# Second cross attention: where the shift turns, row sums and the third ring event stand between the score groups

**Trace summary.** The page is one execution under the profiler, slowest core; times in us unless marked ns, Lnnn a source line. Parts: engine busy times, 40 slices in busy tenths (PEclk is TensorE's granted clock), DMA queues, the critical chain, the costliest instruction groups (busy, mean ns, idle before and its releaser), DMA issues.

```text
span 3600.6 us, 54265 instructions
## 1 busy us (share of the span) xinstructions
PE 3230.0 (90%) x21028; PEld 1042.1 (29%) x21028; DVE 2737.4 (76%) x3420; ACT 1936.0 (54%) x2235; POOL 1629.5 (45%) x1055
## 2 busy tenths in 40 slices
PE   7988888888888889986999999999999999999993
PEld 3411111111111353332333333333333333333332
DVE  5589999999996546767777777777777777777636
ACT  4457777777778745442444444444444444444441
POOL 4210000000000205772667777777777777777770
PEclk8689999999999989998999999999999999999996
DMA  1010000000000000000000000000000000000000
GB/s 59 1 39 1 1 1 1 1 1 1 1 1 1 22 14 1 0 0 12 1 1 1 1 1 1 1 1 1 1 1 1 1 1 1 1 1 1 1 1 6
DMA packets 8046, 16.72 MB, mean 5 GB/s; under 512 B 993, under 2 KB 4322, under 8 KB 7682
## 3 DMA queue, kind: packets, MB, share of 16 engines
q1 hardware_dynamic: 7810, 13.49, 1.1%
HBM read 12.97 MB, written 0.52 MB: 4 GB/s over the span
## 4 chain that ended last, share of the span: by engine, by line
PE 72%; DVE 19%; issue 5%; ACT 2%; POOL 1%; DMA 0%; SPq 0%; DVEq 0%; POOLq 0%; ACTq 0%
PE ps_o L420 30%; PE ps_s L420 26%; PE ps_m L420 12%; DVE mpart L954 6%; DVE arena_a L1118 5%; PE ps_t L420 4%; DVE mpart L956 2%; DVE mx L1050 1%; ACT probs L1307 1%; ACT arena_b L1307 1%; DVE ps_t L1140 1%; DVE recip L1155 1%; DVE arena_b L1042 0%; POOL arena_d L1565 0%; POOL arena_e L349 0%
## 5 line engine op out<-in xcount | busy, mean ns | idle before, releaser
L1118 DVE TENSOR_REDUCE arena_a<-ps_m 128x2 f32<-128x988 f32 x798 | 942.6, 1181 | 373.5 <-PE ps_m L420 370.4
L1457 ACT ACTIVATE probs<-ps_s 128x1024 f32<-128x1024 f32 x408 | 404.8, 1022 | 613.8 <-PE ps_s L420 613.8
L954 DVE TENSOR_REDUCE mpart<-ps_m 128x2 f32<-128x988 f32 x551 | 649.8, 1179 | 66.1 <-PE ps_m L420 33.8
L420 PE MATMUL ps_s<-arena_b,arena_c 64*128 64x512 f16 x4896 | 663.4, 377 | 0.0
L1457 ACT ACTIVATE arena_a<-ps_s 128x1024 f32<-128x1024 f32 x408 | 404.8, 1021 | 332.7 <-PE ps_s L420 332.7
L1307 ACT ACTIVATE probs<-ps_s 128x1024 f32<-128x1024 f32 x408 | 401.6, 1023 | 145.8 <-PE ps_s L420 144.7
L1307 ACT ACTIVATE arena_b<-ps_s 128x1024 f32<-128x1024 f32 x408 | 400.1, 1022 | 82.6 <-PE ps_s L420 81.8
L1530 POOL MEMSET shift_rows<- 128x512 f16 x1 | 0.5, 524 | 907.0 <-DVE arena_b L952 907.0
L420 PE MATMUL ps_o<-probs,arena_a 128*64 128x512 f32 x1632 | 410.2, 609 | 0.0
L956 DVE TENSOR_REDUCE mpart<-ps_t 128x1 f32<-128x494 f32 x553 | 368.2, 666 | 52.0 <-PE ps_m L420 17.9
L420 PE MATMUL ps_o<-arena_a 128*64 128x512 f32 x1632 | 401.1, 600 | 0.0
(11 more groups left out here) (251 smaller groups left out, 3432.1 us busy)
## 6 DMA issues: line engine op xcount, KB each, us to landing
arena_c<-in_ctx_t SPq DMA_DIRECT2D x4, 816.0 KB, 7.4
arena_e<-in_wq_s SPq DMA_DIRECT2D x1, 1024.0 KB, 4.8
arena_d<-in_qw SPq DMA_DIRECT2D x1, 576.0 KB, 4.8
x<-in_x SPq DMA_DIRECT2D x1, 512.0 KB, 4.2
arena_e<-in_wff SPq DMA_DIRECT2D x1, 512.0 KB, 5.6
arena_d<-in_wo_s SPq DMA_DIRECT2D x1, 512.0 KB, 4.1
arena_d<-in_wq_c SPq DMA_DIRECT2D x1, 512.0 KB, 3.4
arena_d<-in_wo_c SPq DMA_DIRECT2D x1, 512.0 KB, 4.3
```

Of the source, the lines that this page charges most:

```text
L420: return pe.matmul(o, l, r, start=start, stop=stop, skip_group_check=True)
L954: dve.tensor_reduce(mpart0[:, b % 2, i:i + 2], max_pair0, AX.X, ALU.max).then_inc(sem("m0_free"), 1)
L1118: dve.tensor_reduce(mpart1[:, h % 2, 2 * p:2 * p + 2], pair1(e)[:, :, 0:MW], AX.X, ALU.max).then_inc(sem("m1_free"), 1)
L1457: act.activation(probs1[n % NSLOT1], ps_s[:, n % 2, :], ACT.Exp).then_inc(sem("p1_exp"), 1)
```

**Old kernel.**

- time, median of 3 (lowest to highest): 3598.87 us (3597.88 to 3604.14)
- profiled execution: its time, its span: 3602.44 us, 3600.6 us
- TensorE busy over the span: 3230.0 us (90%)
- VectorE, ScalarE, GpSimd busy: 76%, 54%, 45%
- 2200 to 2600 us: TensorE, VectorE, ScalarE, GpSimd busy: 384.17, 311.71, 182.36, 293.65 us of 400
- granted clock, 1850 to 3400 us: 1.00
- one exponential of 128x1024 (ScalarE): 1022 ns
- one maximum reduction of 128x988 (VectorE): 1181 ns
- one addition of 128x512 on VectorE: 695 ns

**Task.**

```python
c = layer_norm(context, ctx_gamma)
q = (xq @ W_q).reshape(B, N, HEADS, DIM_HEAD).transpose(0, 2, 1, 3) * SCALE
kv = c @ W_kv
k, v = (kv[..., :DIM_HEAD], kv[..., DIM_HEAD:])
sim = jnp.einsum('bhid,bjd->bhij', q, k)
attn = jax.nn.softmax(sim, axis=-1)
out = jnp.einsum('bhij,bjd->bhid', attn, v)
```

**Modification.** The turn of a head falls due one step later. Turns and sums are dealt out only to points 1 and 2; point 0 takes a maximum or nothing. The event of point 0 moves from between the two score groups into the second group, behind four of its eight matmuls. ScalarE no longer reads the ring at point 0. The order on VectorE is written as before.

```diff
--- before.py
+++ after.py
@@ -117,7 +117,7 @@
 def ring_events1():
 
     events = [(max_due1(PER1 * h + p), "max", h, p) for h in range(H) for p in range(PER1)]
-    events += [(max_due1(PER1 * h + PER1 - 1) + 1 if h else 0, "turn", h, 0) for h in range(H)]
+    events += [(max_due1(PER1 * h + PER1 - 1) + 2 if h else 0, "turn", h, 0) for h in range(H)]
     events += [(KT * (h + 1) + SUMS1, "sums", h, 0) for h in range(H)]
     return sorted(events, key=lambda e: e[0])
 
@@ -132,7 +132,7 @@
     for n in range(0, KTS1, 2):
         at[n, 0] = at[n, 1] = at[n, 2] = -1
         for point, due in ((0, n + 0.5), (1, n + 1), (2, n + 2)):
-            if EVENTS1[min(e + (point == 0), len(EVENTS1) - 1)][0] <= due:
+            if EVENTS1[min(e + (point == 0), len(EVENTS1) - 1)][0] <= due and (point or EVENTS1[e][1] == "max"):
                 at[n, point] = e
                 e += 1
     assert e == len(EVENTS1) - 1, e
@@ -805,7 +805,7 @@
                 else:
                     sums1(h)
 
-            def scores1(n):
+            def scores1(n, ring=-1):
 
                 h, kt = divmod(n, KT)
                 if kt == 0:
@@ -815,6 +815,8 @@
                     pe.wait_ge(sem("p1_exp"), n - 1)
                 ks = slice(kt * P, (kt + 1) * P)
                 for i in range(4):
+                    if i == 2 and ring >= 0:
+                        ring_event1(ring)
                     for f in range(2):
                         r = slice(64 * f, 64 * f + 64)
                         k = (k_one[r, kt // (KT - 1), :], k1[r, ks], k1[r, ks], k2[r, ks])[i]
@@ -850,9 +852,7 @@
 
             for n in range(0, KTS1, 2):
                 scores1(n)
-                if RING1[n, 0] >= 0:
-                    ring_event1(RING1[n, 0])
-                scores1(n + 1)
+                scores1(n + 1, RING1[n, 0])
                 if RING1[n, 1] >= 0:
                     ring_event1(RING1[n, 1])
                 for m in PVS1[n]:
@@ -1472,8 +1472,6 @@
             for n in range(0, KTS1, 2):
                 exp1(n)
                 exp1(n + 1)
-                if RING1[n, 0] >= 0:
-                    read_ring1(RING1[n, 0])
                 if RING1[n, 1] >= 0:
                     read_ring1(RING1[n, 1])
                 for m in PVS1[n]:
```

**Estimate beforehand.** TensorE was taken to bound the stage, waiting only where a ring event needs the single ring tile back. 24 us gone less 9 us come back is net 15: 3598.9 - 15 = 3584 us, range 3574 to 3594.

**Outcome.** Run time went down by 0.63%.

Over 19 runs each, the changed kernel took 3586.1 us (median; 3571.32 to 3604.49) and the kernel before 3604.14 us: a ratio of 0.9937, 95% interval 0.992 to 0.9955, so 16 to 29 us less. The profiled execution took 3575.97 us, its span 3574.2 us.

The account below looks back on a forecast made before the run.

Parts of the forecast that it names:

- The v rounds hide the reading behind point 1, and ScalarE is free behind point 2: ScalarE's reading of turns and sums: moved off point 0, it no longer costs the next event its 1.6 us wait.
- Moving the third event half a group down gives nothing: Between chained maximum events on TensorE: the stall shifts to the following event, its sum staying 1.1 us per pair.
- 15 turns and sums x 1.6 us = 24 us gone: At point 0, one event per head, 15 or so, stops making point 1's event wait 1.6 us: 24 us gone.
- A maximum takes its place, and its pair stalls 1.1 us instead of 0.5: 9 us come back: In pairs whose third event becomes a maximum, the stall grows by 0.6 us, 15 times: 9 us come back.
- The way to the other side: VectorE, 4.95 us of work against a 4.2 us pair, loses 2 us per displaced pair: 3607 us; chance of slower 0.05.

**Why the prediction was right.**

**The cause.** The kernel became 0.63% faster (ratio 0.9937, 0.992 to 0.9955; 3604.14 to 3586.1 us) because no turn or sums event stands between the two score groups of a step pair (point 0) any more. There, ScalarE had the second exponential of the pair ahead of the reading, so TensorE's next event waited 1.6 us for the single ring tile, 14 times. This is shown from two sides. With only the dealing changed (turns and sums at points 1 and 2) and the event of point 0 left between the score groups, the stage (first to last score group) took 1759.1 us, as with the whole change (1759.3; before 1777.6). With nothing changed but ScalarE reading ahead of the second exponential it took 1752.8.

**"The v rounds hide the reading behind point 1, and ScalarE is free behind point 2."** This held: no wait for a reading was left between 2000 and 3400 us, where 19.4 us had been.

**"Moving the third event half a group down gives nothing."** This held for the maxima. With the event of point 0 put inside the second score group and nothing else changed, the ratio was 0.9988 (0.996 to 1.0017), and pairs of three maxima kept their length: two waits of 0.42 us become one of 0.85. What it did save, and the prediction did not name, is 0.42 us ahead of each turn or sums (5.7 us in the stage), because the wait behind those hung on the exponential and not on the event that had moved. It is of no use once they have left point 0; beside the new dealing the place adds nothing.

**"15 turns and sums x 1.6 us = 24 us gone."** The place of the wait was right and its price a little low. There are 14, and each wait was worth 1.78 us: that is what a pair lost when the reading alone was moved. Together they are 24.9 us. The idle time in a wait's row is counted from the modelled end of the last matmul, 0.38 us behind its start, while in a running stream the next ones start 0.22 us behind. A wait of 1.61 us therefore keeps the next matmul 1.61 + 0.38 - 0.22 = 1.77 us later than it would have been. The Trainium skill, page "TensorE: Matmul & The Clock Gate", section "Single matmul latency", gives (398 + 512) / 2.4 = 379 ns for one bf16 matmul of 512 columns over the whole array. The trace's 377 ns, for 64 rows of f16, agrees. Under "Back-to-back issue gap" the same page of the Trainium skill gives 216 ns from start to start for isolated matmuls, and about 131 ns each in a sustained stream. The trace has two 64-row matmuls starting 3 to 4 ns apart and the next two 0.22 us behind them, so it agrees with the 216 ns only if two such matmuls are counted as one.

**"A maximum takes its place, and its pair stalls 1.1 us instead of 0.5: 9 us come back."** The step was right and its size too large. Once its reading is not waited for, a turn or sums as third event made a step pair 0.96 us longer, from its first score group to the next pair's (5.07 against 4.11 us for a turn, 5.72 against 4.77 for sums); a third maximum makes it 1.40 us longer (5.52 against 4.12). The difference is 0.44 us and not 0.6, and 14 times that is 6.2 us. So 24.9 - 6.2 = 18.7 us net by the lengths of pairs, 18.3 in the stage, where the forecast had 24 - 9 = 15. The medians differ by 18.0, and the interval of the ratio, 16 to 29 us, begins just above the forecast gain. That the forecast's 3584 us stands so near 3586.1 is in part luck: it set out from 3598.9 us, while the kernel before took 3604.1 in these runs, 5 us more, and the gain was forecast 3 us too small.

**The way to the other side, "VectorE falls behind in the displaced pairs",** did not happen. In the place looked at, in the kernel after, VectorE sat idle ahead of each of the three reductions, and did its additions behind the third:

```profile
2285.02 1.19 DVE L1118 TENSOR_REDUCE arena_a<-ps_m 128x2 f32<-128x988 f32 x1 [2.97 <-PE ps_m L420]
2286.69 1.19 DVE L1118 TENSOR_REDUCE arena_a<-ps_m 128x2 f32<-128x988 f32 x1 [0.48 <-PE ps_m L420]
2288.36 1.19 DVE L1118 TENSOR_REDUCE arena_a<-ps_m 128x2 f32<-128x988 f32 x1 [0.48 <-PE ps_m L420]
2289.47 1.49 DVE L1140 TENSOR_TENSOR ps_t<-ps_t,arena_a 128x512 f32<-128x512 f32 x2
```

The pair in front holds a turn or sums, which VectorE need not reduce, and that gives the 2.97 us. It is not needed for the short pair: six three-maxima pairs of the first head, with a plain pair in front, took 5.52 us too. What does make VectorE late is more work between two reductions. In the kernel before, in one of the seven pairs of 6.07 us:

```profile
2211.06 1.18 DVE L1118 TENSOR_REDUCE arena_a<-ps_m 128x2 f32<-128x988 f32 x1
2212.15 0.94 DVE L1155 RECIPROCAL recip<-arena_d 128x128 f32<-128x128 f32 x1
2213.01 1.12 DVE L1118 TENSOR_REDUCE arena_a<-ps_m 128x2 f32<-128x988 f32 x1
```

The pair of 5.75 us that was looked at (from 2322.44) has a reciprocal of 0.94 us in the same place. Both kinds are the same before and after the change. None of the 14 new pairs took more than 5.52 us.

**What to carry to other kernels.**

Where several engines share one small tile, ask of each use how long the reader's program order keeps it, and not only how long the reading takes: a reading of 0.6 us cost 1.8 because an exponential that was not ready stood ahead of it, on an engine that was idle. Two cures worked here: moving the producer to a point where the reader is free (18 us), or moving the reading up in the reader's program (25 us, with one line moved). The first cure costs something, since other work must take the freed place (6 us here). Before moving an event, ask what the next wait hangs on. Where it hung on the moved event's own reduction, the move only split the same stall differently (5.52 us either way); where it hung on an exponential, the move saved the 0.42 us ahead of the event.

**What the runs showed of the hardware.**

The same kernel's time varied by about 1% from run to run (3571.32 to 3604.49 us over 19). The traces suggest that the variation comes from ahead of the stage: with the same program outside it, the six traces (one of each kernel) put the stage's first score group between 1700.6 and 1721.1 us, while what follows the last score group took 110 to 111 us in each. The granted clock differs most in the first 200 us. The kernel with the change but its event of point 0 left between the score groups, then the one with the change but for the turn's due time (columns: window; length; busy time of PE, PEld, DVE, ACT, POOL; granted clock; DMA share; GB/s):

```profile
0.00:200.00 200.00, 171.77 (x537) 66.48 (x537) 124.81 (x170) 97.60 (x176) 78.36 (x73) 0.83 0.13 40
```

```profile
0.00:200.00 200.00, 178.89 (x498) 73.10 (x498) 108.06 (x150) 89.07 (x165) 69.33 (x64) 0.72 0.08 27
```

Matmuls run at either 1.2 or 2.4 GHz; a mean of 0.83 or 0.72 says that they spent a different part of the stretch at the lower level, and 39 fewer matmuls were done by its end. These two are the traces in which the stage began earliest and latest. The other four do not follow in order (with a mean of 0.87 the stage began at 1705.3 us, with 0.75 at 1712.9), so the clock of this stretch is not shown to be the whole reason. Why it differs was not tried.

From 1850 to 3400 us, inside the stage, the clock was 1.00 in all six, and pairs of one kind agree there to 0.01 us from one kernel to the next. That is why a difference of 6 us could be read from the stage's length where twelve whole runs could not tell it.
